# Local attention: the maxima of both banks of scores in one instruction, and both biases in one product

## The edit

One reduction reads both banks (1024 columns) and writes 8 maxima; one product makes all 8 biases. Before, each bank had its own reduction and its own product, and the order on VectorE was reduction, product, reduction, product. The counts of the semaphores stay: each instruction now adds 2. ScalarE, TensorE and GpSimd keep their programs.

```diff
-        def soft(b, p, u):
+        def soft(b, p):
+
             dve.wait_ge(*s.scored(b + 1))
-            dve.wait_ge(*s.biased(2 * b + u - 1))
-            dve.tensor_reduce(fields.most[:, u, :], m.ps[4 + u][:, :].rearrange("p (c s) -> p c s", c=W), AXX,
-                              ALU.max, negate=True).then_inc(s.maxed.sem, 1)
-            dve.wait_ge(*s.maxed(2 * b + u + 1))
+            dve.wait_ge(*s.biased(2 * b))
+            dve.tensor_reduce(fields.most.rearrange("p u c -> p (u c)"),
+                              m.banks[:, 4:6, :].rearrange("p u (c s) -> p (u c) s", c=W), AXX,
+                              ALU.max, negate=True).then_inc(s.maxed.sem, 2)
+            dve.wait_ge(*s.maxed(2 * b + 2))
             dve.wait_ge(*s.powered(b + 1))
-            dve.wait_ge(*s.exped(2 * b + u - 1))
+            dve.wait_ge(*s.exped(2 * b))
             inverse = fields.RN[:, p, 0:LH].rearrange("p (c w) -> p w c", w=2)
-            dve.tensor_tensor(fields.bias[:, u, :], fields.most[:, u, :], inverse[:, u],
-                              ALU.mult).then_inc(s.biased.sem, 1)
+            dve.tensor_tensor(fields.bias[:, :, :], fields.most[:, :, :], inverse,
+                              ALU.mult).then_inc(s.biased.sem, 2)
...
             if on[2]:
-                soft(b, p, 0)
-                soft(b, p, 1)
+                soft(b, p)
```

## The program it belongs to

```python
q, k = l2norm(q) * qs, l2norm(k) * ksc
q, k = rotary_xpos(q, k)
...
sim = jnp.einsum('bhwid,bhwjd->bhwij', bq, bk)          # bq holds q * 8
mask = (i < j) | (i > j + WINDOW) | (j == -1)           # WINDOW = 64
sim = jnp.where(mask, -jnp.finfo(sim.dtype).max, sim)
attn = jax.nn.softmax(sim, axis=-1)
out = jnp.einsum('bhwij,bhwjd->bhwid', attn, bv)
...
x = x + o @ wo
```

## The kernel as it stood

| what | value |
|---|---|
| time, median of 3 runs | 2954.86 us (2948.78 to 2960.17) |
| the profiled execution: its own time, its span | 2964.32 us, 2962.5 us |
| first and last start of the bias product (L1344) | 474.3 us, 1207.3 us |
| 1000 to 1100 us: busy PE, DVE, ACT, POOL | 96.72, 76.62, 74.79, 67.66 us |
| 1000 to 1100 us: granted clock of TensorE | 1.00 |
| 1000 to 1180 us: ACT waiting at L1264 for DVE L1344 | 37.1 us, 18 times |
| 1000 to 1180 us: PE waiting at L1157 for ACT L1290 | 2.1 us, 9 times |
| 1000 to 1180 us: PE waiting at L1172 for DVE L1362 | 3.1 us, 9 times |

### One profiled run, no edit

One profiled execution on the slowest core, in us unless ns is written; L12 is line 12 of the kernel. 1 busy time (PEld: TensorE's weight loads), 2 busy tenths in 40 slices (PEclk: granted clock), 3 DMA queues, 4 the chain that ended last, 5 costly groups with the idle time before them and its releaser, 6 DMA issues. The chain is left out here.

```text
span 2962.5 us, 70730 instructions
## 1 busy us (share of the span) xinstructions
PE 2487.6 (84%) x21920; PEld 1720.6 (58%) x21920; DVE 2058.6 (69%) x5105; ACT 1733.1 (59%) x3462; POOL 1822.9 (62%) x2178
## 2 busy tenths in 40 slices
PE   6879977999888999877899846589689888988983
PEld 4545644666656666543577644366466656656662
DVE  4765656777657777657677688577858767776876
ACT  4654556777527777421566562467367656746754
POOL 4744646666417666326988576476658657765764
PEclk9988998999999999989999967799899999999997
DMA  4221210000000000000000000022012102202201
GB/s 163 90 74 57 78 35 1 0 0 0 1 0 1 0 0 0 1 17 0 1 0 0 14 15 2 22 89 70 17 52 95 50 22 87 88 1 74 94 13 29
DMA packets 101694, 100.21 MB, mean 34 GB/s; under 512 B 10193, under 2 KB 98577, under 8 KB 100881
## 3 DMA queue, kind: packets, MB, share of 16 engines
q1 hardware_dynamic: 101520, 98.04, 10.1%
HBM read 17.06 MB, written 2.10 MB: 6 GB/s over the span
## 5 line engine op out<-in xcount | busy, mean ns | idle before, releaser
L715 DVE TENSOR_REDUCE small<-banks 128x8 f32<-128x1024 f32 x384 | 465.7, 1218 | 161.1 <-PE banks L594 157.4
L567 POOL CAST blocks<-stack 32x512 fp32r<-32x512 f32 x768 | 474.5, 618 | 73.2 <-PE banks L608 16.5
L670 ACT ACTIVATE ring<-banks 128x1024 f32<-128x1024 f32 x384 | 393.2, 1024 | 146.7 <-PE banks L608 139.6
L1053 POOL TENSOR_TENSOR small<-small,C 128x4 f32<-128x4 f32 (+1 forms) x128 | 157.6, 1231 | 375.3 <-DVE small L1016 370.9
L608 PE MATMUL banks<-blocks,stack 128*128 128x512 f32 x768 | 310.4, 483 | 21.9 <-ACT ring L670 11.1
L1264 ACT ACTIVATE arena<-banks,arena 128x128 f32<-128x128 f32 x512 | 191.7, 461 | 130.3 <-DVE arena L1344 130.3
L650 PE MATMUL banks<-ring 128*32 128x128 f32 x6144 | 215.2, 282 | 3.5 <-ACT ring L687 1.6
L650 PEld LDWEIGHTS banks<-ring 128*32 128x32 f32 x6144 | 162.2, 112 | 76.5 <-issue 45.0
L1146 PE MATMUL banks<-W,arena 128*128 128x512 f32 x384 | 200.2, 604 | 2.6 <-ACT arena L1299 2.6
L1133 POOL TENSOR_TENSOR arena<-arena,C 128x16 f32<-128x16 f32 x64 | 185.9, 2905 | 12.9 <-DVE arena L1370 12.5
L530 POOL TENSOR_TENSOR arena<-arena,ring 128x256 f32<-128x256 f32 x192 | 140.0, 735 | 84.1 <-PE banks L608 43.1
(11 more groups left out here) (283 smaller groups left out, 6619.9 us busy)
## 6 DMA issues: line engine op xcount, KB each, us to landing
stack<-ring SPq DMA_DIRECT2D x384, 128.0 KB, 2.1
stack<-arena SPq DMA_DIRECT2D x192, 128.0 KB, 2.1
W<-experts SPq DMA_DIRECT2D x4, 1220.0 KB, 5.6
W<-weights SPq DMA_DIRECT2D x1, 4422.0 KB, 16.2
ring<-ctx_t SPq DMA_DIRECT2D x16, 256.0 KB, 2.8
blocks<-small SPq DMA_DIRECT2D x192, 16.0 KB
X<-x SPq DMA_DIRECT2D x4, 512.0 KB, 6.4
out<-X SPq DMA_DIRECT2D x8, 256.0 KB, 2.3
```

What stands on the lines that cost most here:

```text
L567: pool.tensor_copy(m.QB[rows, t.par, :, j, :], m.Qd[rows, t.slot, :, t.half].bitcast(F32)).then_inc(s.blocked.sem, 1)
L670: act.activation(m.PTS[:, (2 * t.at + u) % 3], m.banks[:, 4:6, :], ACT.Exp, scale=scale).then_inc(s.exped.sem, 1)
L715: dve.tensor_reduce(m.mxs[:, t.par, 2 * u:2 * u + 2, :], m.banks[:, 2 * u:2 * u + 2, :].rearrange("p j (r s) -> p j r s", r=NU), AXX, ALU. ...
L1053: pool.tensor_tensor(m.rv[:, p, 0:n], m.ve[:, p, 0:n], m.c("minus_half")[:, 0:n], ALU.pow).then_inc(s.rstd.sem, 1)
```

## On the chip

The kernel now needs 1.1% more time.

The kernel became slower: 2986.34 us (median of 4 runs, 2981.43 to 2989.97) against 2955.19 us before (median of 4 runs). The ratio is 1.0106, with a 95% interval of 1.0081 to 1.0130. The profiled execution took 2985.75 us, its span is 2984.0 us. From the first exponentials of the local attention to the last (the MLP between the two layers included) the traces show 734.2 us before and 760.7 us after. Outside that stretch, where the program is the same, the two traces have 2228.3 us and 2223.3 us. This part alone differs by 12 us among the eight traces of this document (2216.3 to 2228.4 us), and the execution traced before was 9 us above the median, so it cannot tell a few microseconds.

What follows compares the result with a forecast made beforehand. The prediction took the TensorE-ScalarE loop to bound each 10.02 us step; a 0.53 us delay exceeds 0.34 us of slack by 0.19 us, so the loop runs over VectorE: 64 x 0.19 = 12 us, 2967 us, range 2956 to 2977 us.

Steps and rivals of the forecast that it cites:

- side branch: VectorE's maximum and bias, beside the TensorE-ScalarE loop: they release the first bank's exponentials, with 0.34 us of slack.
- the way to a faster kernel that the forecast named: VectorE's earlier end frees TensorE's wait for the addition, ScalarE catches up: 64 x 0.17 us = 11 us, 2944 us.
- the slack: On VectorE's branch before ScalarE's squares: 0.21 us of idle time and 0.13 us of earlier start, in all 0.34 us.
- so they start 0.53 us later: First bank's exponentials wait for a maximum over 1024 columns, 1.218 us in place of 0.69 us.
- the forecast's sum: Delay exceeds slack by 0.19 us a step; over 2 layers of 32 sequences, 64 x 0.19 us = 12 us.
- VectorE's tail of the step: VectorE's end of each step: some 0.4 us earlier without one maximum, one product and their gaps; ScalarE's loop no shorter.

## Afterwards

### Why the prediction was right in direction and too small

The forecast was 2967 us, 12 us slower; the kernel took 2986 us, 31 us slower, and 28 us when the change was measured again. The main cause of the slowdown: the exponentials of the first bank of scores had about 0.30 us of slack, and the change starts them 0.68 us later, because they now wait for a reduction over 1024 columns in place of 512 (0.53 us) and for two semaphore waits that counting by 2 sets apart (0.07 us each). The rest, 0.37 us, lengthens each of the 64 steps of the local attention: 24 us of the 28 to 31 us measured. The other 4 to 7 us are not explained; the part of the kernel outside the local attention, which is the same program, differs by 12 us among the traces. A kernel with the second bank's maxima left out and everything else of the change kept started them 0.14 us later and was no slower than before (0.9987 of its time, 0.9976 to 0.9998). Over six kernels with delays from 0.14 to 0.68 us, the step stayed at 10.02 to 10.03 us up to a delay of 0.27 us and then grew by about what lay above 0.30 us: 10.10 at 0.38, 10.25 at 0.54, 10.29 at 0.59, 10.39 us at 0.68.

- Right: the work taken off VectorE buys nothing. The forecast said that VectorE stands on a side branch and that TensorE and ScalarE hand the step to each other. With the second bank's maxima left out, VectorE had 0.86 us less between the maximum and the next work, and the step was 10.03 us against 10.02 us; VectorE then waited longer for ScalarE and TensorE. This also removes the way to a faster kernel that the forecast named, TensorE freed of its wait for the addition to x: that wait (3.1 us in 18 steps) vanished, and the idle time came back at the mix of the values, where TensorE's wait for ScalarE grew from 2.1 to 5.8 us in 18 steps, 0.32 us in every step.
- Right: the slack. The forecast had 0.34 us, from 0.21 us of idle time of ScalarE and 0.13 us of overlap of its instructions; the steps show about 0.30 us. With the first maximum cut to 768 columns in place of 512, in the kernel before, the exponentials started 0.27 us later and the step stayed at 10.02 us.
- Wrong: the size of the delay. The step that failed is "so they start 0.53 us later": they start 0.68 us later. That term counted only the longer reduction (1.218 us against 0.69 us), and that part was right: it takes 1.225 us. It left out that each merged instruction also adds 2 to its semaphore, to keep the counts that the other engines wait for. With that, the last wait ahead of the instruction stands in VectorE's queue by itself, once ahead of the maximum (it starts 1.39 us after the scores begin, not 1.32) and once ahead of the bias (0.19 us behind the maximum's end, not 0.12). With the merge kept and both instructions adding 1, the exponentials started 0.54 us later, the step took 10.25 us and the kernel was slower by 12 us. That is the forecast's sum, in part by luck: 64 x 0.23 us of its step make 15 us. By the steps the two waits thus cost 24 - 15 = 9 us; the measured times, 12 us against 28 to 31 us, lie further apart, and the rest of that distance is not explained. The same two waits made VectorE's tail of the step end less early than forecast: the next instruction behind the biases starts 2.92 us after the scores begin, before 3.18 us, so 0.26 us and not 0.4 us.
- An excess of 0.15 us on a delay of 0.53 us seems small, but the slack is subtracted first: 0.53 - 0.34 = 0.19 us became 0.68 - 0.30 = 0.38 us, and the cost of a step doubled. The range of 2956 to 2977 us did not allow for that.

Not enough by itself: that both maxima come before the first bias. With two separate maxima made first and then two products, counted by 1, the exponentials started only 0.38 us later, most of it inside the slack, and the kernel lost 0.12%. Two maxima that do not depend on each other overlap (1.29 us for both), and the first product starts 1.20 us after the first maximum began, before the second has ended; the product behind the merged maximum started 1.37 us after it began, 0.14 us after its end. This is why merging (0.54 us) was worse than reordering (0.38 us). The Trainium skill, page "VectorE: DVE Perf Modes", section "The DRAIN you can't avoid", says that the next instruction waits for the flush behind the one ahead, and that one which is not held starts earlier. The trace agrees as far as it goes: the second maximum started 0.61 us after the first, whose record lasts 0.69 us; the flush has no row between them.

### What to carry to other kernels

Before two instructions are merged, ask who waits for the first of them: here the merged instruction gave its first result only when all of it was done. Work taken off VectorE was worth nothing here, because the step did not wait for its last instruction; the start of the first consumer, measured from the common producer, decided. And where a delay is set against slack, what exceeds the slack counts in full (here 0.07 us twice in each step), so look at the queue's own instructions in the trace (waits, register operations), not only at the busy time.

### What the runs showed of the hardware that was not expected

An instruction of VectorE that adds 2 to a semaphore had the last of its waits as a separate instruction of the queue (21 ns in the records), where the same instruction adding 1 had none but in the first 3 or 4 steps of the layer. Its start came 0.07 us later each time: the reduction 1.37 against 1.30 us after the scores begin, the product 1.42 against 1.35 us after the reduction, each with the same register instruction ahead. That instruction counts too: where the queue had one of 57 ns in place of one of 40 ns, the reduction behind it started 0.02 us later (1.39 against 1.37 us); this was read from the traces and not tested alone. Whether the chip's instruction cannot hold both or the compiler does not join them, the runs do not tell.

A maximum over two PSUM banks cost what its length says: 0.42 and 0.69 us for 256 and 512 columns of one bank, 0.96 and 1.225 us for 768 and 1024 columns of two, that is 0.26 to 0.27 us for each 256 columns more. Nothing was added for crossing from one bank into the other.
